# Transformer block on 8 cores: eps as an empty group of the variance aggregate, preparation ahead of x, filler products on TensorE

## The chip, the cores and the metric

One Trainium2 chip, all 8 of its cores, the same program on each. The metric is the device time of the slowest core in microseconds, as the median over runs. Each core works on two sequences of 256 tokens by 128 channels, called A and B in the program; the weights go whole to every core.

## The reference, cut to what matters

```python
# attention block on layer_norm(x), EMB = 128, 16 heads of 8, T = 256
h = layer_norm(x)
k, q, v = (pattention(h, K, V) for K, V in ((kK, kV), (qK, qV), (vK, vV)))
o = causal_sdpa(heads(q), heads(k), heads(v))
x = pattention(o, pK, pV) + x_in
a = pattention(layer_norm(x), fK, fV) + x      # pattention: softmax(scale * x @ K.T) @ V
x = x0 + _layernorm(a)
# feed-forward with weights quantized to -1, 0, 1 by their mean absolute value
h = relu(_layernorm(x) @ Wq1.T + b1)
out = x + _layernorm(h @ Wq2.T + b2)
# every layer norm: (x - mean) / sqrt(var + 1e-5)
```

## The kernel before

All work is written out by hand, engine by engine: each engine has a list of pieces, `in_order([...])`, and runs them strictly in that order; semaphores (`Track`) make a piece wait for the piece of another engine that it needs. Nothing is reordered at build time. A piece is named with its sequence (A or B), and mostly with a token tile t (0 or 1) of 128 tokens.

The stages of one sequence are these.

- **Opening.** VectorE takes statistics of x (`qkv_stats`), GpSimd makes the reciprocal root (`qkv_rstd`), VectorE normalises (`qkv_ln`), TensorE transposes (`qkv_ln_T`), ScalarE copies (`qkv_lnT`), TensorE makes the q, k, v logits (`qkv_logits`), VectorE takes maxima (`qkv_max`), ScalarE the exponentials (`qkv_exp`), VectorE sums and probabilities (`qk_rsum`, `qk_prob`). Then come transposes, the products with V, and a split of q and k in a high and a low part (`k_high`, `k_low` and so on) that DMAs stack in `strips`; those tiles are cleared first (`clear_strips`). TensorE starts with `warm`, WARM products of `ones` with itself in bank d of A. `ones` is written by VectorE.
- **Attention.** `row` makes scores of 4 groups of heads in four PSUM banks, `attn_max` takes their maxima (12 reductions of 128x512 per sequence on VectorE, in three pieces 0, 1, 2), `max_T` and a DMA (`move_max`) put the maxima into the strips, `col` makes the shifted scores transposed, `attn_exp` the exponentials (3 x 4 per sequence on ScalarE), `pv` the products with v.
- **Tails**, for each sequence and tile: normalise heads, project (`proj_...`), a layer norm, the second attention over fixed keys (`mix_...`), a layer norm, and the feed-forward (`z_...`, `up`, `down`, `ffn_...`). Each tail has four layer norms. In each, VectorE makes `bn_stats` and `bn_aggr`, GpSimd adds eps with a tensor_scalar (`p_var`, `m_var`, `z_var`, `u_var`, lines 434, 442, 450, 458) and raises to the power -0.5 with a second instruction that waits for the first, and VectorE uses the result.

Beside these, the quantization of the weights: ScalarE sums |W| (`weight_sums`), TensorE adds over partitions, VectorE makes the threshold, GpSimd compares and subtracts (`quantize`, twice). The result is first needed by `up`. GpSimd also makes a transpose identity, two masks for `row` and `col`, clears the v tiles (`clear_v`) and normalises the residual (`keep_x1`).

The table `USES` gives each step its PSUM banks out of eight (0 to 3 are a to d of A, 4 to 7 of B); a step waits for the last reader of the step that had its bank before (`await_bank`). Loads are issued by SyncE in a list of its own, on one queue; x of B is loaded by ScalarE's queue.

## Time and profile before

| | |
|---|---|
| median of 3 runs | 85.78 us (85.75 to 85.91) |
| time of the profiled execution | 85.12 us |
| its span, slowest core (core 0) | 83.2 us |
| spans of all cores | 80.8 to 83.2 us |
| busy of the span, core 0 | TensorE 78%, VectorE 63%, ScalarE 49%, GpSimd 42% |
| chain that ended last | TensorE 48%, VectorE 27% |

The span is the time from the first to the last instruction of a core; the time of the run has 1.9 us more around it. TensorE's granted clock is given as a share of 2.4 GHz: 1.00 is that level, 0.50 is 1.2 GHz. A float32 product of 128x128 is recorded as two matmul instructions, and is so counted in the profile's rows.

### The profile page before, as it was taken

To read this page: it belongs to the slowest core of one execution; us is meant where nothing else is said; L and a number is where in the kernel's file an instruction comes from. 1 tells how busy PE (TensorE), PEld (TensorE's weight loads), DVE (VectorE), ACT (ScalarE), POOL (GpSimd) and SP (SyncE) were. 2 spreads that over 40 slices of the span, in tenths; PEclk is the share of its full clock that TensorE was granted. 3 is DMA by queue.
4 is the path that set the end of the run, shared out by engine and by line. 5 is a ranking of instruction groups with operands and counts; after the bars stand their busy time and mean duration, and the time that the engine had idled before them with its cause. 6 is when DMAs were issued, how large, how long until landed. Compare 5 with 4: busy or idle time off the path is not lost.

```text
span 83.2 us, 1807 instructions; the slowest of 8 cores (80.8 to 83.2 us)
## 1 busy us (share of the span) xinstructions
PE 65.0 (78%) x625; PEld 48.0 (58%) x630; DVE 52.2 (63%) x161; ACT 41.2 (49%) x125; POOL 35.0 (42%) x67
## 2 busy tenths in 40 slices
PE   0089985626989994999999999998699789899700
PEld 0089951514766561675776665795259369699600
DVE  0344028899179798490799553488778686657560
ACT  4190039757701308259627569782484458281500
POOL 3048899000000029999990210048403333736440
PEclk9999999999555999999999999999999999999996
DMA  0868350007300046000000000000000000000112
GB/s 19 220 146 294 72 164 0 0 0 254 124 4 8 4 150 232 4 0 8 0 4 0 8 8 0 0 8 0 0 0 0 0 0 0 8 0 0 32 32 63
DMA packets 3480, 3.88 MB, mean 47 GB/s; under 512 B 464, under 2 KB 2832, under 8 KB 3472
## 3 DMA queue, kind: packets, MB, share of 16 engines
q1 hardware_dynamic: 3328, 3.64, 14.3%
q10 hardware_dynamic: 144, 0.13, 0.5%
q8 instruction: 5, 0.08, 0.4%
q14 instruction: 3, 0.02, 0.1%
HBM read 1.90 MB, written 0.26 MB: 26 GB/s over the span
## 4 chain that ended last, share of the span: by engine, by line
PE 48%; DVE 27%; issue 6%; POOL 6%; ACT 5%; DMA 3%; POOLq 1%; DVEq 0%; ACTq 0%
DVE a_nmax L683 9%; PE bank_d L826 7%; DMA x_in<-in_x 3%; PE bank_b L962 3%; PE bank_a L819 2%; PE bank_b L1057 2%; ACT q_exp L502 2%; PE bank_b L1009 2%; PE bank_d L935 2%; PE bank_c L875 2%; DVE q_nmax L637 2%; DVE m_nmax L730 2%; PE bank_a L856 1%; PE bank_b L916 1%; PE bank_a L1009 1%
## 5 line engine op out<-in xcount | busy, mean ns | idle before, releaser
L424 POOL TENSOR_SCALAR W_neg<-W_sb,W_nthr 128x512 f32<-128x512 f32 x2 | 4.0, 2004 | 16.2 <-DVE W_nthr L616 16.2
L826 PE MATMUL bank_d<-ones 128*128 128x128 f32 x24 | 5.5, 428 | 4.4 <-DVE ones L604 4.4
L826 PEld LDWEIGHTS bank_d<-ones 128*128 128x128 f32 x24 | 5.2, 332 | 4.4 <-DVE ones L604 4.4
L434 POOL TENSOR_SCALAR p_var<-p_mv 128x1 f32<-128x1 f32 x4 | 0.8, 191 | 14.7 <-DVE p_mv L722 14.6
L531 ACT ACTIVATE probs<-bank_d 128x512 f32<-128x512 f32 x9 | 5.6, 617 | 0.7 <-remote 0.5
L962 PE MATMUL bank_b<-probs,v_head 128*32 128x128 f32 x160 | 5.2, 275 | 0.2 <-DVE y L717 0.2
L683 DVE TENSOR_REDUCE a_nmax<-bank_c 128x2 f32<-128x512 f32 (+1 forms) x7 | 4.8, 682 | 0.5 <-PE bank_c L916 0.5
L683 DVE TENSOR_REDUCE a_nmax<-bank_b 128x2 f32<-128x512 f32 (+1 forms) x5 | 3.4, 683 | 2.4 <-PE bank_b L916 2.4
L683 DVE TENSOR_REDUCE a_nmax<-bank_a 128x2 f32<-128x512 f32 (+1 forms) x7 | 4.6, 682 | 0.4 <-remote 0.4
L962 PEld LDWEIGHTS bank_b<-probs,v_head 128*32 128x32 f32 x160 | 4.1, 109 | 0.9 <-ACT probs L531 0.6
L531 ACT ACTIVATE probs<-bank_a 128x512 f32<-128x512 f32 x5 | 3.1, 616 | 2.7 <-remote 2.7
L683 DVE TENSOR_REDUCE a_nmax<-bank_d 128x2 f32<-128x512 f32 (+1 forms) x5 | 3.4, 683 | 1.3 <-PE bank_d L916 1.3
L911 PE MATMUL bank_c<-strips 32*128 32x256 f32 (+1 forms) x18 | 4.1, 375 | 0.0
L935 PE MATMUL bank_d<-strips 32*128 32x128 f32 x36 | 4.0, 283 | 0.0
L426 POOL TENSOR_SCALAR W_pos<-W_sb,W_thr 128x512 f32<-128x512 f32 x2 | 4.0, 1997 | 0.0
L911 PE MATMUL bank_b<-strips 32*128 32x128 f32 (+1 forms) x14 | 3.7, 374 | 0.0
L911 PE MATMUL bank_a<-strips 32*128 32x256 f32 (+1 forms) x18 | 3.6, 377 | 0.2 <-DVE a_nmax L683 0.2
L911 PE MATMUL bank_d<-strips 32*128 32x128 f32 (+1 forms) x14 | 3.7, 358 | 0.0
L935 PEld LDWEIGHTS bank_d<-strips 32*128 32x128 f32 x36 | 3.2, 185 | 0.8 <-issue 0.4
L637 DVE TENSOR_REDUCE q_nmax<-bank_b 128x3 f32<-128x384 f32 x2 | 1.1, 547 | 3.9 <-PE bank_b L842 3.9
L875 PE MATMUL bank_c<-V_sb,vT_prob 128*128 128x128 f32 x8 | 1.7, 358 | 2.1 <-DVE vT_prob L658 2.1
L935 PE MATMUL bank_a<-strips 32*128 32x128 f32 x20 | 3.1, 289 | 0.1
(262 smaller groups left out, 223.8 us busy)
## 6 DMA issues: line engine op xcount, KB each, us to landing
strips<-kq_parts SPq DMA_DIRECT2D x6, 256.0 KB, 2.5
W_sb<-in_W SPq DMA_DIRECT2D x1, 512.0 KB, 6.1
pfV_sb<-in_pfV SPq DMA_DIRECT2D x1, 320.0 KB, 2.9
pfKT_sb<-in_pfKT SPq DMA_DIRECT2D x1, 256.0 KB, 4.9
out<-x_out SPq DMA_DIRECT2D x4, 64.0 KB, 1.6
...
```

Of the source, the lines that this page charges most:

```text
L424: nc.gpsimd.tensor_scalar(W_neg[:, i, :], W_sb[:, i, :], W_nthr[:, i:i + 1], 1.0, ALU.is_lt, ALU.mult)\
L426: nc.gpsimd.tensor_scalar(W_pos[:, i, :], W_sb[:, i, :], W_thr[:, i:i + 1], 1.0, ALU.is_gt, ALU.mult)\
L502: nc.scalar.activation(s.q_exp[:, t, i, :], (s.b, s.c)[t][:, i * NP:(i + 1) * NP], ACT.Exp, bias=s.q_nmax[:, t, i:i + 1], accum_out=s.q_su ...
L531: nc.scalar.activation(dst, bank_of(s, f"col{u}", g)[:].rearrange("p (a b) -> p a b", a=G), ACT.Exp)\
L637: nc.vector.tensor_reduce(s.q_nmax[:, t, :], (s.b, s.c)[t][:, 0:3 * NP].rearrange("p (a b) -> p a b", a=3), axis=AX.X, op=ALU.max, negate= ...
L683: nc.vector.tensor_reduce(s.a_nmax[:, t, g, js[0]:js[-1] + 1], bank_of(s, f"row{u}", g)[:].rearrange("p (a b) -> p a b", a=len(js)), axis= ...
L826: mm(A.d[:, 0:P], ones[:], ones[:], start=True, stop=True)
L875: last = mm(s.c[:, t * C:(t + 1) * C], s.vT_prob[:, t * P:(t + 1) * P], V_sb[:, 2, :], start=True, stop=True)
L911: mm(bank_of(s, f"row{u}", g)[:, n * keys:(n + 1) * keys], strip[:, 1, t * P:(t + 1) * P], strip[:, 0, 0:keys], start=n == 0, stop=False, ...
L935: last = mm(bank_of(s, f"col{u}", g)[:, j * P:(j + 1) * P], strip[:, 0, keys * P:(keys + 1) * P], strip[:, 1, t * P:(t + 1) * P], start=j ...
L962: last = mm(bank_of(s, f"out{t}")[32 * g:32 * g + 32, half * P:(half + 1) * P], v_rows[:, keys, at:at + 32], probs, start=(j, keys) == (0, ...
L1009: mm(tail_bank(s, t, "mix_logits")[:], s.fT[:, tile(t)], pfKT_sb[:, NP:NP + NF], start=True, stop=True)\
```

## The change

Six things change.

1. **Eps in the aggregate.** The statistics tiles of the tails become one tile of nine columns per layer norm: six that `bn_stats` writes, and three that GpSimd fills once, a group with count 0, mean 0 and a sum of squares of 128 eps. `bn_aggr` over nine columns then gives the variance with eps added, and the 16 tensor_scalar instructions on GpSimd go.
2. **Opening, before x.** VectorE writes `ones` and clears A's strips first; GpSimd makes the masks ahead of the first `qkv_rstd`.
3. **Loads.** W is issued right after x, the rest moves back; ScalarE's `weight_sums` moves ahead of all exponentials.
4. **Fillers on TensorE.** WARM is 15 instead of 12, and 24 products of `ones` are put between pieces: eight `fill_opening` into an unused half of bank d of A, and eight pieces `fill` of two products each, for which `USES` has a bank. Nobody waits for a filler's result.
5. **Order of the opening.** B's opening no longer interleaves with A's on ScalarE and VectorE; on TensorE both q and k of B are done ahead of `row` of A.
6. **Order of the rest.** Banks and order of all later pieces are new on all engines (the lists are too long to show; the pieces are the same).

```diff
+            s.tail_stats = own("tail_stats", [P, 4, NT, 9])
...
-            s.pool_tail = [track(f"pool_tail{t}_", ["var", "rstd", "mix_var", "mix_rstd", "z_var", "z_rstd",
-                                                    "u_var", "u_rstd"]) for t in range(NT)]
+            s.pool_tail = [track(f"pool_tail{t}_", ["rstd", "mix_rstd", "z_rstd", "u_rstd"]) for t in range(NT)]
...
-        WARM = 12
+        WARM = 15
...
-                (load_x, A), (load, KT_sb[:], KT, K_loaded), (load, b1_sb[:], b[:, 0:FC], b_loaded),
-                (load, pfKT_sb[:, NP:NP + NF], pfKT[:, NP:NP + NF], pf_loaded),
+                (load_x, A), (load, W_sb[:].rearrange("p a c -> p (a c)"), W, W_loaded), (load, KT_sb[:], KT, K_loaded),
                 (load, V_sb[:].rearrange("p a c -> p (a c)"), V, V_loaded),
...
+            def make_eps_group(s):
+
+                nc.gpsimd.memset(s.tail_stats[:, :, :, 6:8], 0.0).then_inc(*pool_prep.done(f"no_count{s.n}"))
+                nc.gpsimd.memset(s.tail_stats[:, :, :, 8:9], EPS * C).then_inc(*pool_prep.done(f"eps{s.n}"))
...
             def proj_rstd(s, t):
                 pool.wait_ge(*s.dve_tail[t].at("mv"))
-                nc.gpsimd.tensor_scalar(s.p_var[:, t:t + 1], s.p_mv[:, t, 1:2], 1.0, EPS, ALU.mult, ALU.add)\
-                    .then_inc(*s.pool_tail[t].done("var"))
-                pool.wait_ge(*s.pool_tail[t].at("var"))
-                nc.gpsimd.tensor_tensor(s.p_rstd[:, t:t + 1], s.p_var[:, t:t + 1], power[:, 0:1], ALU.pow)\
+                nc.gpsimd.tensor_tensor(s.p_rstd[:, t:t + 1], s.p_mv[:, t, 1:2], power[:, 0:1], ALU.pow)\
                     .then_inc(*s.pool_tail[t].done("rstd"))
...
-                nc.vector.bn_stats(s.p_stats[:, t, :], s.y1[:, t, :]).then_inc(*s.dve_tail[t].done("stats"))
+                nc.vector.bn_stats(s.tail_stats[:, 0, t, 0:6], s.y1[:, t, :]).then_inc(*s.dve_tail[t].done("stats"))
                 dve.wait_ge(*s.dve_tail[t].at("stats"))
-                nc.vector.bn_aggr(s.p_mv[:, t, :], s.p_stats[:, t, :]).then_inc(*s.dve_tail[t].done("mv"))
+                nc.vector.bn_aggr(s.p_mv[:, t, :], s.tail_stats[:, 0, t, :]).then_inc(*s.dve_tail[t].done("mv"))
...
+            def fill_opening(s):
+
+                mm(s.d[:, T:T + P], ones[:], ones[:], start=True, stop=True)
+
+            def fill(name, times):
+
+                await_bank(A, name)
+                for _ in range(times):
+                    mm(bank_of(A, name)[:, 0:P], ones[:], ones[:], start=True, stop=True)
```

GpSimd's queue from `power` on, behind the identity. Before:

```order
L371 MEMSET power 128x4
L401 TENSOR_SCALAR q_var0<-q_mv0 128x2
L405 TENSOR_TENSOR q_rstd0<-q_var0,power 128x2
L401 TENSOR_SCALAR q_var1<-q_mv1 128x2
L405 TENSOR_TENSOR q_rstd1<-q_var1,power 128x2
L411 TENSOR_SCALAR q_var0<-q_mv0 128x2
L414 TENSOR_TENSOR q_rstd0<-q_var0,power 128x2
L411 TENSOR_SCALAR q_var1<-q_mv1 128x2
L414 TENSOR_TENSOR q_rstd1<-q_var1,power 128x2
```

Now (`q_var` and `q_rstd` are the first layer norm, line 368 and 369 the new group):

```order
L364 MEMSET power 128x4
L368 MEMSET tail_stats0 128x8x2
L369 MEMSET tail_stats0 128x8
L368 MEMSET tail_stats1 128x8x2
L369 MEMSET tail_stats1 128x8
L372 MEMSET ident_bf 128x128
L374 AFFINE_SELECT ident_bf<-ident_bf 128x128
L377 MEMSET row_mask 128x512
L379 AFFINE_SELECT row_mask<-row_mask 128x512
L384 MEMSET col_mask 128x512
L386 AFFINE_SELECT col_mask<-col_mask 128x512
L399 TENSOR_SCALAR q_var0<-q_mv0 128x2
```

Four small memsets and both masks (which stood behind the first layer norms) now stand ahead of the first `q_var`.

ScalarE's queue from the clearing of B's strips on (`hT` is the transposed input, `W_abs` the absolute weights). Before:

```order
L478 ACTIVATE strips1<-ones 128x4x256 x2
L478 ACTIVATE hT0<-bank_a0 128x256
L478 ACTIVATE hT1<-bank_a1 128x256
L502 ACTIVATE q_exp0,q_sum0<-bank_b0,q_nmax0 128x128 x2
L502 ACTIVATE q_exp0,q_sum0<-bank_c0,q_nmax0 128x128 x2
L502 ACTIVATE q_exp1,q_sum1<-bank_b1,q_nmax1 128x128
L502 ACTIVATE q_exp0,q_sum0<-bank_b0,q_nmax0 128x128
```

Now:

```order
L464 ACTIVATE strips1<-ones 128x4x256 x2
L464 ACTIVATE hT0<-bank_a0 128x256
L464 ACTIVATE hT1<-bank_a1 128x256
L478 ACTIVATE W_abs,W_sums<-W_sb 128x512 x2
L488 ACTIVATE q_exp0,q_sum0<-bank_b0,q_nmax0 128x128 x2
L488 ACTIVATE q_exp0,q_sum0<-bank_c0,q_nmax0 128x128 x2
L488 ACTIVATE q_exp0,q_sum0<-bank_b0,q_nmax0 128x128
```

The two sums of |W| came behind the exponentials; now they stand ahead of the first. The exponentials of A, six of them, are together, and A's high parts follow without one of B between.

TensorE's queue from its start (`bank_d<-ones` are the warm and filler products, each two instructions in the profile). Before:

```order
L826 MATMUL bank_d0<-ones 128x128 x12
L819 MATMUL bank_a0<-ident,h_ln0 128x128 x2
L819 MATMUL bank_a1<-ident,h_ln1 128x128 x2
L842 MATMUL bank_b0<-KT_sb,hT0 128x384
L842 MATMUL bank_c0<-KT_sb,hT0 128x384
L842 MATMUL bank_b1<-KT_sb,hT1 128x384
L842 MATMUL bank_c1<-KT_sb,hT1 128x384
L819 MATMUL bank_a0<-ident,q_prob0 128x128 x2
L819 MATMUL bank_d0<-ident,q_prob0 128x128 x2
```

Now:

```order
L814 MATMUL bank_d0<-ones 128x128 x15
L807 MATMUL bank_a0<-ident,h_ln0 128x128 x2
L818 MATMUL bank_d0<-ones 128x128
L807 MATMUL bank_a1<-ident,h_ln1 128x128 x2
L818 MATMUL bank_d0<-ones 128x128
L840 MATMUL bank_b0<-KT_sb,hT0 128x384
L840 MATMUL bank_c0<-KT_sb,hT0 128x384
L818 MATMUL bank_d0<-ones 128x128
L840 MATMUL bank_b1<-KT_sb,hT1 128x384
L818 MATMUL bank_d0<-ones 128x128 x2
L840 MATMUL bank_c1<-KT_sb,hT1 128x384
L818 MATMUL bank_d0<-ones 128x128 x2
```

Fillers stand behind each of the first steps; the first logits have 16 products of `ones` ahead of B's transposes and one behind.

## Rows read from the trace of the kernel before

**Rows 1.** Spans of two of the cores, with their mean granted TensorE clock.
```profile
...
core 0: 83.2 us, clock 0.951
...
core 3: 80.8 us, clock 0.992
```

**Rows 2.** Stretches 20 to 28 us, of core 0 and of core 3.
```profile
core 0: us, PE busy (x) PEld busy (x) DVE busy (x) ACT busy (x) POOL busy (x), PEclk, DMA share, GB/s
20.00:24.00 4.00, 3.71 (x26) 2.92 (x28) 1.90 (x8) 1.98 (x6) 0.00 (x0) 0.55 0.36 130
24.00:28.00 4.00, 3.67 (x25) 2.46 (x23) 3.16 (x6) 0.38 (x1) 0.00 (x0) 0.59 0.03 8
...
core 3: us, PE busy (x) PEld busy (x) DVE busy (x) ACT busy (x) POOL busy (x), PEclk, DMA share, GB/s
20.00:24.00 4.00, 3.55 (x34) 2.43 (x33) 2.87 (x9) 2.15 (x7) 0.00 (x0) 1.00 0.25 84
```

**Rows 3.** Core 0 in order of time: start us, us, engine, line, operation.
```profile
...
4.38 5.49 PE L826 MATMUL bank_d<-ones 128*128 128x128 f32 x24 [4.38 <-DVE ones L604]
...
5.31 0.71 POOL L405 TENSOR_TENSOR q_rstd<-q_var,power 128x2 f32<-128x2 f32 x1 [0.15 <-POOL q_var L401]
...
10.86 0.88 PE L842 MATMUL bank_b<-KT_sb,hT 128*128 128x384 f32 x2 [0.34 <-ACT hT L478]
...
15.84 0.91 DVE L607 MEMSET strips<- 128x1024 f32 x1 [0.16 <-issue]
...
19.30 0.68 PE L875 MATMUL bank_c<-V_sb,vT_prob 128*128 128x128 f32 x4 [2.06 <-DVE vT_prob L658]
...
20.69 0.62 ACT L492 ACTIVATE W_abs<-W_sb 128x512 bf16<-128x512 f32 x1
...
21.82 0.19 ACT L492 ACTIVATION_READ_ACCUMULATOR W_abs<-W_sb 128x1 f32 x1
...
24.61 0.69 DVE L683 TENSOR_REDUCE a_nmax<-bank_a 128x4 f32<-128x512 f32 x1 [0.35 <-remote]
...
34.34 0.69 DVE L683 TENSOR_REDUCE a_nmax<-bank_d 128x4 f32<-128x512 f32 x1 [1.29 <-PE bank_d L916]
```

**Rows 4.** Core 3 in order of time.
```profile
...
10.01 0.88 PE L842 MATMUL bank_b<-KT_sb,hT 128*128 128x384 f32 x2 [0.35 <-ACT hT L478]
...
12.98 0.75 DVE L649 TENSOR_SCALAR q_prob<-q_exp,q_rsum 128x128 f32<-128x128 f32 x1
...
22.75 0.68 DVE L683 TENSOR_REDUCE a_nmax<-bank_a 128x4 f32<-128x512 f32 x1
...
31.88 0.69 DVE L683 TENSOR_REDUCE a_nmax<-bank_d 128x4 f32<-128x512 f32 x1 [1.29 <-PE bank_d L916]
```

**Rows 5.** Core 0 by stretch: columns as in rows 2.
```profile
...
38.91:79.10 40.19, 36.77 (x406) 27.79 (x407) 27.70 (x93) 23.38 (x73) 16.99 (x34) 1.00 0.01 3
79.10:83.20 4.10, 0.00 (x0) 0.00 (x0) 1.44 (x5) 0.00 (x0) 0.88 (x2) 0.84 0.17 48
```

**Rows 6.** Core 0 in order of time, GpSimd alone: the masks.
```profile
...
9.26 0.20 POOL L374 MEMSET ident_bf<- 128x128 bf16 x1
...
10.52 0.65 POOL L381 TENSOR_SCALAR_AFFINE_SELECT row_mask<-row_mask 128x512 bf16<-128x512 bf16 x1
...
13.25 0.52 POOL L386 MEMSET col_mask<- 128x512 bf16 x1
13.92 0.67 POOL L388 TENSOR_SCALAR_AFFINE_SELECT col_mask<-col_mask 128x512 bf16<-128x512 bf16 x1
```

**Rows 7.** DMA issues of the page: KB each, median us from issue to landing.
```profile
...
W_sb<-in_W SPq DMA_DIRECT2D x1, 512.0 KB, 6.1
```

**Rows 8.** GpSimd's groups by line: the variance step of one tail stage.
```profile
...
L434 POOL TENSOR_SCALAR p_var<-p_mv 128x1 f32<-128x1 f32 x4 | 0.8, 191 | 14.7 <-DVE p_mv L722 14.6
```

**Rows 9.** Core 0, the chain that ended last: start us, us, what.
```profile
...
55.89 0.80 POOL x L419
```

More of the change, by code:

```diff
@@ new lines, in build_block @@
+                (A, "ln_T:1", (3,)), (B, "att_T:1", (1,)), (A, "mix_logits:1", (7,)), (B, "o_T:1", (4,)),
+                (B, "ln_T:0", (6,)), (A, "fill1", (0,)), (B, "logits:1", (2,)), (B, "mix_logits:0", (5,)),
+                (B, "prob_T:1", (3,)), (A, "fill2", (1,)), (B, "out:1", (4,)), (A, "mix_prob_T0:1", (6,)),
+                (A, "fill7", (0,)), (A, "mix_prob_T1:1", (2,)), (A, "mix_out:1", (7,)), (B, "ln_T:1", (3,)),
+                (B, "mix_prob_T0:0", (1,)), (B, "mix_prob_T1:0", (6,)), (B, "mix_logits:1", (0,)), (A, "z_T:0", (4,)),
@@ L881, in await_bank @@
                 owner, name, at = user_before(s, step, g)
+                if name.startswith("fill"):
+                    return
                 if name in "abcd":
@@ L1061, in _ @@
             in_order([
-                (warm,), (qkv_ln_T, A), (qkv_ln_T, B), (qkv_logits, A, 0), (qkv_logits, A, 1), (qkv_logits, B, 0),
-                (qkv_logits, B, 1), (k_prob_T, A), (q_prob_T, A), (k, A), (q, A), (v_prob_T, A), (v, A), (k_prob_T, B),
-                (v_prob_T, B), (k, B), (v, B), (row, A, 0), (weight_sums,), (q_prob_T, B), (row, A, 1), (max_T, A, 0),
-                (q, B), (row, A, 2), (col, A, 0), (max_T, A, 1), (row, B, 0), (pv, A, 0), (col, A, 1), (att_T, A, 0),
@@ new lines, in _ @@
+                (q_prob_T, A), (k, A), (q, A), (v_prob_T, A), (v, A), (fill, "fill6", 2), (k_prob_T, B), (q_prob_T, B),
+                (weight_sums,), (v_prob_T, B), (k, B), (q, B), (row, A, 0), (row, A, 1), (v, B), (max_T, A, 0),
+                (row, A, 2), (fill, "fill5", 2), (fill, "fill4", 2), (col, A, 0), (max_T, A, 1), (row, B, 0),
+                (col, A, 1), (pv, A, 0), (col, A, 2), (att_T, A, 0), (row, B, 1), (o_T, A, 0), (max_T, B, 0),
+                (pv, A, 1), (row, B, 2), (proj_logits, A, 0), (pv, A, 2), (col, B, 0), (proj_prob_T, A, 0),
@@ new lines, in _ @@
+                (att_T, A, 1), (max_T, B, 1), (proj_out, A, 0), (fill, "fill3", 2), (o_T, A, 1), (pv, B, 0),
+                (proj_logits, A, 1), (mix_ln_T, A, 0), (att_T, B, 0), (col, B, 1), (proj_prob_T, A, 1),
+                (mix_logits, A, 0), (o_T, B, 0), (col, B, 2), (mix_prob_T, A, 0, 0), (proj_logits, B, 0),
+                (mix_prob_T, A, 0, 1), (proj_out, A, 1), (mix_out, A, 0), (proj_prob_T, B, 0), (pv, B, 1),
+                (proj_out, B, 0), (pv, B, 2), (mix_ln_T, A, 1), (att_T, B, 1), (mix_logits, A, 1), (o_T, B, 1),
@@ new lines, in _ @@
+                (mix_ln_T, B, 0), (fill, "fill1", 2), (proj_logits, B, 1), (mix_logits, B, 0), (proj_prob_T, B, 1),
+                (fill, "fill2", 2), (proj_out, B, 1), (mix_prob_T, A, 1, 0), (fill, "fill7", 2), (mix_prob_T, A, 1, 1),
+                (mix_out, A, 1), (mix_ln_T, B, 1), (mix_prob_T, B, 0, 0), (mix_prob_T, B, 0, 1), (mix_logits, B, 1),
+                (z_T, A, 0), (mix_out, B, 0), (up, A, 0, 0), (mix_prob_T, B, 1, 0), (mix_prob_T, B, 1, 1),
+                (up, A, 0, 1), (z_T, A, 1), (mix_out, B, 1), (up, A, 1, 0), (down, A, 0), (up, A, 1, 1), (z_T, B, 0),
@@ L1082 @@
+                (down, A, 1), (up, B, 0, 0), (z_T, B, 1), (up, B, 0, 1), (up, B, 1, 0), (up, B, 1, 1), (down, B, 0),
+                (down, B, 1), (fill, "fill0", 2)])
 def kernel(L0_attn_x, L0_attn_qK, L0_attn_qV, L0_attn_kK, L0_attn_kV, L0_attn_vK, L0_attn_vV, L0_attn_pK, L0_attn_pV,
```

174 lines of the change are left out of this document (73 added, 101 removed).

## The prediction

> **What bounds the kernel now.** I read the list of the cores first. All run the same program, but core 0 takes 83.2 us at a mean granted clock of 0.951 and core 3 takes 80.8 us at 0.992 [rows 1]. The stretches say where: from 20 to 28 us core 0 has 0.55 and 0.59 of the clock, that is mostly the 1.2 GHz level, while core 3 has 1.00 [rows 2]. Just ahead, TensorE of core 0 had stood idle for 2.06 us, until 19.30 [rows 3]. The timelines give what it costs. The reduction that opens `attn_max` of B starts at 34.34 on core 0 and at 31.88 on core 3 [rows 3, 4]: 2.46 us, and the spans differ by 2.4, so nothing of it is won back.
>
> The timeline of core 0 shows the opening as a chain of short steps with idle between them. `ones` waits for x, so the 24 records of `warm` begin only at 4.38 and end at 9.87, and the first logits start at 10.86 [rows 3]. On core 3, where those records run faster, they start at 10.01 [rows 4]. VectorE clears A's strips at 15.84 in two memsets of 0.91, right in the chain. From the first reduction of B on (34.34) it takes 48.9 us to the end, on core 3 as well (80.8 - 31.88 = 48.9). That second part is bound by TensorE: from 38.91 to 79.10 it is busy 36.77 of 40.19 us, idle 3.4, at a clock of 1.00; a tail of 4.1 us follows [rows 5].
>
> **The change part by part.** I follow a core at full clock, in microseconds of the span. Waits of 0.04 to 0.16 between engines are in the steps.
>
> *Opening, to the first logits.* VectorE needs nothing for `ones`, so TensorE starts near 1.0 instead of 4.38. Its 30 records take 5.2 to 6.9 (0.17 to 0.23 each; core 0's 24 took 5.49), to 6.2 to 7.9. GpSimd now has four small memsets and both masks ahead of x. The masks took 9.26 to 11.17 (with `ident_bf`) and 13.25 to 14.59, together 3.25 us [rows 6]; the memsets cost at least nothing and at most 0.2 each, what 128x128 of `ident_bf` takes, and I take 0.5 for the four. From the end of `power` near 1.5 GpSimd is free at 5.2. Before, its first power step began at 5.31, 0.15 behind a variance step of 0.19, so the first variance began near 4.97. So 0.25 is lost there, but A now comes first. A's root is ready at 6.3, B's at 7.4, B's normalised tile at 8.0, its transposes and one filler (0.21) end at 8.5, and the first logits start there: 2.4 earlier than 10.86 on core 0, 1.5 than 10.01 on core 3. The two clears now lie under the wait for x. Bounds of masks and clears together: 0 if VectorE's memsets and GpSimd's do not disturb each other; 1.8 (two of 0.91) if they queue. No row has two memsets side by side; the nearest is a `q_prob` of core 3 that took 0.75 beside a GpSimd memset, and there it was VectorE that waited, not GpSimd [rows 4]. So I take 0. The Trainium skill, page "SBUF — State Buffer", section "Who interferes with whom", says that a VectorE instruction with at most one SBUF input outside its two-port modes does not contend with GpSimd; by that the sum keeps this 0, and by the other bound it would be 1.8 longer.
>
> *W and its sums.* W is issued at 1.2 instead of 3.05. It took 6.1 us from issue to landing, behind several other loads [rows 7]; now only x is ahead of it, so at the very latest it lands at 7.3. ScalarE reaches the sums at 8.8, behind B's copy, and they take 1.32 (20.69 to 22.01) [rows 3], to 10.15. A's first maximum is there at 10.0, so the move costs 0.2 here and takes 1.3 out of B's chain.
>
> *To the first `attn_max` of A.* Exponentials of A at 0.35 each from 10.2; the probabilities of the second tile at 12.3. `clear_v` lies beside them again, so 0.3 more, somewhat under what core 3's 0.75 has over the usual 0.28 [rows 4]. Transposes 12.6, high parts 14.3 and 14.8, low parts to 15.6 (no clears between). B's exponentials run from 15.2 to 17.3, its probabilities are ready at 17.6, its q and k products start at 18.3 and end at 19.3, `row` of A starts behind them, and VectorE is free for it after B's low part at 20.2. So `attn_max` A starts at 20.3, against 24.61 and 22.75 [rows 3, 4].
>
> *To `attn_max` of B.* The twelve reductions of A go at 0.60 apart, 7.2 us, to 27.5 (before, q's low part, the threshold and slow score products lay between). Then `max_T` and `row` of B: 1.3 idle, as at 34.34. New is that `row` of B has bank 6 behind `v_out` of B, which VectorE does after those twelve: 0.3 more. B starts at 29.1: 5.2 earlier than core 0's 34.34, 2.8 earlier than core 3's. One fill pair each of `fill5` and `fill4` (0.43) lies in TensorE's waits for these reductions and costs nothing; on a busy TensorE the two would cost 0.86.
>
> ScalarE now does `max_T` A 1 ahead of the first four exponentials, which go some 2 us later against the reductions; but TensorE has `col` A 1 at the same place as before, since it waits for the same DMA, and ScalarE catches up within `attn_exp` A 2. I cost it at nothing; if it were not hidden it would cost 2.
>
> *Second part, 48.9 us.* (a) The removed variance steps are 0.19 long [rows 8] plus 0.08 of wait, 0.27 each. Six of the sixteen stand on the chain (from 55.04 to 79.73, the last in the tail): 1.6. The aggregate over nine columns instead of six costs 0 to 0.02 each. (b) `keep_x1` of B, 0.80 on the chain at 55.89 ahead of a variance step [rows 9], is now long done, since the threshold and with it `quantize` come some 10 us earlier: up to 0.8. (c) Fillers: `fill3`, `fill1`, `fill2`, `fill7`, four pairs, 1.7 of TensorE's time; the last, `fill0`, stands behind everything. (d) What (a) and (b) can give is capped by TensorE: 3.4 of idle, of which the fillers take 1.7 if all fall in idle time; if none does they cost 1.7. I take (a) and (b) as 2.4, less half the fillers 0.85, less 0.25 for what the cap takes: -1.3. Bounds: -2.0 and +1.7.
>
> *Sum.* Against the profiled core: 83.2 - 5.2 - 1.3 = 76.7 us of span, with 1.9 around it 78.6, against its 85.12. The median of the runs shown lies 0.66 above that execution; I keep the offset less a little, since some of it may be the clock: **79.1 us**, 6.7 less than 85.78.
>
> **The rivals.**
>
> *The clock is lost once more in the opening.* The fillers are there between the logits and up to `q_prob_T`; but `v` of A still waits for a copy, about 1.1 us of idle after 14.7, and there is idle before the logits. For it: before, even a core of the same program kept the clock and others not. Against: idle was 2.06 at 19.30, and the 16 records of the opening's fillers and the earlier start leave no gap so long. Price 2.0 to 2.4 on the slowest core: 81.3.
>
> *The second part gives back.* Four pairs and a new order on five strict queues, on the engine that has 3.4 idle in 40. For it: [rows 5]. Against: the removed steps shorten just the waits that make that idle. From -1.3 to +1.7: up to 82.1, typically 81.
>
> *The opening gains less,* because masks, W or a wait I have not seen hold A back: 1.8 for the queued memsets: 80.9.
>
> *The second part gives all its idle.* -2.0 there and the full loss of the clock gone from the median too: 77.6.
>
> *Slower: the clock falls in the second part.* Denser work on all eight cores; at 1.2 GHz each microsecond of TensorE's work costs another one, so from 6.7 of its 36.8 us at that level the gain is gone, and with 8 the time is 87. Against it: the row of that part has 1.00 throughout [rows 5]. The Trainium skill, page "TensorE: Matmul & The Clock Gate", section "Part 1: The HAM clock gate", tells of a current limit that takes a whole die to 13/16 when three of its cores run dense products; 36.77 us would become 45.3, 8.5 more, and the time 87.6. By that rule this dense part should have shown it already, and the trace does not agree.
>
> **How the numbers follow.** Forecast as summed, within 77.9 to 80.4: 0.62. Clock lost once: 0.13. Second part gives back: 0.10. Opening gains less: 0.05. All idle gone: 0.06. Slower: 0.03, and 0.01 for no difference. The range reaches over all the faster cases but their ends: 77.3 to 82.0. A measurement of this kernel tells about 0.2% from no change; faster by more than that 0.96, within it 0.01, slower 0.03.
>
> **What would show it.** Right: the products of `ones` from about 1 us, the first logits of A near 8.5, the two sums of |W| before the first exponential without a wait on a DMA; the first reduction of A near 20.3 and of B near 29.1; a clock of 1.00 between 10 and 60 us on every core; GpSimd's `p_rstd` directly behind `p_mv`; TensorE idle below 3.4 in the 40 us before its last product. Wrong: `q_rstd` waiting behind masks beyond 5.5, a slice at half clock in the opening, or TensorE waiting for a piece behind which another is ready, above all ScalarE's late first exponentials.

## The result, and the profile after

The changed kernel takes **79.97 us** (median of 4 runs, 79.86 to 81.99); the kernel before, on the same chip, takes 85.77. The ratio is 0.932, with a 95% interval of 0.929 to 0.935. On a second chip it was 79.92 (6 runs, 79.73 to 80.19), a ratio of 0.933 (0.930 to 0.936). The forecast was 79.1 in 77.3 to 82.0. In some runs a core shows a lower mean clock than the others and the time is some microseconds longer, and the ratios are taken without them: in that of 81.99 it is core 3, with 0.948 and a span of 80.2 us where the others have at most 78.2.

The profiled execution took 79.86 us; its slowest core has a span of 78.1. First the list of the cores, which answers to [rows 1]:

```profile
core 3: 77.8 us, clock 0.996
core 4: 78.1 us, clock 0.997
core 7: 77.1 us, clock 1.000
```

The spread of 80.8 to 83.2 has shrunk to 77.1 to 78.1. Next the timeline of core 4 (start, duration, engine, line, output and inputs, count, and in brackets the idle time before and what ended it), which answers to [rows 3, 4, 6]:

```profile
5.19 0.71 POOL L403 TENSOR_TENSOR q_rstd<-q_var,power 128x2 f32<-128x2 f32 x1 [0.15 <-POOL q_var L399]
8.35 0.81 PE L840 MATMUL bank_b<-KT_sb,hT 128*128 128x384 f32 x2
8.61 0.62 ACT L478 ACTIVATE W_abs<-W_sb 128x512 bf16<-128x512 f32 x1
9.83 0.35 ACT L488 ACTIVATE q_exp<-bank_b,q_nmax 128x128 f32<-128x128 f32 x1
10.93 1.21 DVE L637 TENSOR_SCALAR q_prob<-q_exp,q_rsum 128x128 f32<-128x128 f32 x2
11.04 0.95 POOL L392 MEMSET v_head<- 128x1024 f32 x1
12.59 0.44 PE L807 MATMUL bank_a<-ident,q_prob 128*128 128x128 f32 x2 [0.37 <-DVE q_prob L637]
16.12 0.68 PE L873 MATMUL bank_c<-V_sb,vT_prob 128*128 128x128 f32 x4 [1.20 <-DVE vT_prob L646]
...
20.71 0.69 DVE L671 TENSOR_REDUCE a_nmax<-bank_b 128x4 f32<-128x512 f32 x1 [0.56 <-remote]
...
29.68 0.69 DVE L671 TENSOR_REDUCE a_nmax<-bank_a 128x4 f32<-128x512 f32 x1 [1.19 <-PE bank_a L916]
```

The first root starts at 5.19 and the first logits at 8.35 (forecast 5.2 and 8.5). W's sums begin at 8.61 without a wait for the load. A's first reduction is at 20.71 (forecast 20.3), B's at 29.68 (forecast 29.1; before 34.34 on core 0). Then the two stretches that answer to [rows 5]: from just behind the first product of `row` B 1 (34.34) to the end of the last product of `down`, and the tail. The columns are the stretch, its length, busy time and count of each engine, the granted clock, the share of the DMA engines, GB/s.

```profile
34.41:73.35 38.94, 37.85 (x424) 29.42 (x427) 28.44 (x95) 23.22 (x72) 8.21 (x15) 1.00 0.02 5
73.35:78.10 4.75, 0.42 (x4) 0.23 (x3) 1.34 (x5) 0.00 (x0) 0.62 (x2) 0.95 0.11 30
```

The first stretch is 38.94 us, 39.01 from the first product on, where it was 40.19: -1.2. TensorE is idle for 1.1 us of it in place of 3.4, at a clock of 1.00. (The new order puts slightly other pieces between these two points, so the experiments below start from B's first reduction.) But the tail, from which a step of 0.27 was taken, is 4.75 us where it was 4.10. Its rows:

```profile
73.70 0.20 DVE L766 BATCH_NORM_AGGREGATE u_mv<-tail_stats 128x2 f32<-128x9 f32 x1
73.97 0.56 POOL L447 TENSOR_TENSOR u_rstd<-u_mv,power 128x1 f32<-128x1 f32 x1 [0.57 <-DVE u_mv L766]
74.16 1.19 SPq L340 DMA_DIRECT2D out<-x_out  x2
74.64 0.35 DVE L740 SCALAR_TENSOR_TENSOR x_out<-u_ln,u_rstd,x 128x128 f32<-128x128 f32 x1 [0.25 <-POOL u_rstd L447]
```

The root stands directly behind the aggregate, and the last store is issued at 75.0. What is late comes behind that: the view of the tensor `out` gives, for the four stores, the time from issue to landing. In the kernel before it was 1.5, 1.6 and 1.6 (least, median, most) on core 0. Here, on core 4, it is

```profile
DMA to landing us min/median/max: 1.6/1.7/2.6
```

and the longest is the last one, for which the end waits. On the eight cores the longest is 2.0 to 2.7.

### The profile page after: what moved, and what is told of

Same layout as the page of the kernel before. It is cut to its first block, busy times and chain, and to the rows that moved or that the text cites. A ratio compares the mean times of both kernels' runs of the same rounds, so it can differ in the third digit from the quotient of the medians.

```text
span 78.1 us, 1902 instructions; the slowest of 8 cores (77.1 to 78.1 us)
## 1 busy us (share of the span) xinstructions
PE 67.1 (86%) x679; PEld 51.4 (66%) x684; DVE 53.1 (68%) x161; ACT 40.9 (52%) x125; POOL 31.6 (40%) x55
## 4 chain that ended last, share of the span: by engine, by line
PE 46%; DVE 21%; ACT 9%; POOL 8%; issue 6%; DMA 3%; POOLq 1%; another core or an unknown queue 1%; DVEq 0%
DVE a_nmax L671 12%; PE bank_d L935 3%; PE bank_a L807 3%; DMA strips<-nmaxT 3%; PE bank_c L962 3%; PE bank_c L1057 3%; PE bank_b L807 3%; PE bank_d L807 3%; ACT probs L517 3%; PE bank_b L1009 2%; PE bank_a L1043 2%; POOL q_rstd L403 2%; PE bank_a L824 2%; PE bank_a L854 2%; ACT W_abs L478 2%
## 5 line engine op out<-in xcount | busy, mean ns | idle before, releaser
L432 POOL TENSOR_TENSOR p_rstd<-p_mv,power 128x1 f32<-128x1 f32 x4 | 2.2, 558 | 20.9 <-DVE p_mv L710 20.9
L442 POOL TENSOR_TENSOR z_rstd<-z_mv,power 128x1 f32<-128x1 f32 x4 | 2.2, 548 | 6.6 <-DVE z_mv L756 6.6
L671 DVE TENSOR_REDUCE a_nmax<-bank_b 128x4 f32<-128x512 f32 (+1 forms) x6 | 4.1, 682 | 0.6 <-remote 0.6
L517 ACT ACTIVATE probs<-bank_c 128x512 f32<-128x512 f32 x6 | 3.7, 610 | 0.5 <-remote 0.5
L447 POOL TENSOR_TENSOR u_rstd<-u_mv,power 128x1 f32<-128x1 f32 x4 | 2.2, 551 | 3.5 <-DVE u_mv L766 3.5
L824 PE MATMUL bank_a<-ones 128*128 128x128 f32 x24 | 3.5, 276 | 0.0
L935 PE MATMUL bank_c<-strips 32*128 32x128 f32 x24 | 3.3, 283 | 0.2 <-DVE a_nmax L671 0.2
L962 PE MATMUL bank_c<-probs,v_head 128*32 128x128 f32 x96 | 3.2, 276 | 0.0
L437 POOL TENSOR_TENSOR m_rstd<-m_mv,power 128x1 f32<-128x1 f32 x4 | 2.2, 548 | 2.6 <-DVE m_mv L734 2.6
L417 POOL TENSOR_SCALAR x<-x_in,q_mv,q_rstd 128x128 f32<-128x128 f32 x4 | 3.1, 789 | 0.1
```

The source lines that it names most:

```text
L417: nc.gpsimd.tensor_scalar(s.x1[:, t, :], s.x_in[:, t, :], s.q_mv[:, t, 0:1], s.q_rstd[:, 0, t:t + 1], ALU.subtract, ALU.mult).then_inc(*s. ...
L517: nc.scalar.activation(dst, bank_of(s, f"col{u}", g)[:].rearrange("p (a b) -> p a b", a=G), ACT.Exp)\
L671: nc.vector.tensor_reduce(s.a_nmax[:, t, g, js[0]:js[-1] + 1], bank_of(s, f"row{u}", g)[:].rearrange("p (a b) -> p a b", a=len(js)), axis= ...
L824: mm(bank_of(A, name)[:, 0:P], ones[:], ones[:], start=True, stop=True)
L935: last = mm(bank_of(s, f"col{u}", g)[:, j * P:(j + 1) * P], strip[:, 0, keys * P:(keys + 1) * P], strip[:, 1, t * P:(t + 1) * P], start=j ...
L962: last = mm(bank_of(s, f"out{t}")[32 * g:32 * g + 32, half * P:(half + 1) * P], v_rows[:, keys, at:at + 32], probs, start=(j, keys) == (0, ...
```

## The experiments

Eleven further kernels ran, and the changed one once more. They ran on three chips, on which the kernel before took 85.67 to 85.77 us, so that medians can be compared. I compare landmarks of the timelines as well, since each belongs to one part of the change. The table gives the slowest core of the profiled execution (for the third row core 0, since its slowest core had lost its clock): first logits, A's first reduction, B's first reduction, from there to the end of the last `down` product, and the tail.

| kernel | median us | logits | A | B | B to `down` | tail | span |
|---|---|---|---|---|---|---|---|
| before | 85.7 | 10.86 | 24.61 | 34.34 | 44.75 | 4.11 | 83.2 |
| changed | 79.97 | 8.35 | 20.71 | 29.68 | 43.65 | 4.75 | 78.1 |
| changed, variance in two steps | 82.16 | 8.36 | 20.73 | 29.70 | 45.08 | 5.28 | 80.1 |
| changed, no VectorE waits for the group | 79.06 | 8.36 | 20.77 | 29.75 | 43.68 | 3.70 | 77.1 |
| before with the epsilon group | 84.24 | 11.15 | 24.92 | 34.71 | 43.80 | 3.93 | 82.4 |
| before with 12 fillers | 83.66 | 11.47 | 23.80 | 32.94 | 44.74 | 4.09 | 81.8 |
| before with the preparation | 79.77 | 8.33 | 19.86 | 29.01 | 44.75 | 4.09 | 77.8 |
| before with both | 79.82 | 8.31 | 19.85 | 29.00 | 44.74 | 4.15 | 77.9 |

From B to `down` the cores differ little: 44.74 to 44.85 before, 43.25 to 43.65 in the changed kernel. Its tail is 4.12 to 4.84 over the cores, where it was 4.09 to 4.11.

**Without the last filler pair.**

```diff
-                (down, B, 1), (fill, "fill0", 2)])
+                (down, B, 1)])
```

> The changed kernel without its last pair of filler products (fill0, issued behind the last down projection). Theory T: the last store lands 2.6 us after its issue in the changed kernel, where it took 1.6 before, because something that comes with the longer program of TensorE (its last instructions being fetched) meets the store; without the pair the landing returns to about 1.6 us and the span falls by about 1.0, to 77.1; the median is then near 79.0. Rival R1: the landing belongs to the new order of the last rows, not to the pair; the landing stays at 2.6 and the time stays within 0.2 us of the changed kernel's. Rival R2: the pair keeps the clock up for the last down products; it stands behind them, so nothing is expected of it.

79.76 us (6 runs, 79.41 to 80.23). The last landing stays at 2.2 to 3.1 on the eight cores. Theory T fell, R1 stands so far.

**The variance back in two steps.**

```diff
-    nc.gpsimd.tensor_tensor(s.p_rstd[:, t:t + 1], s.p_mv[:, t, 1:2], power[:, 0:1], ALU.pow)
+    nc.gpsimd.tensor_scalar(s.p_var[:, t:t + 1], s.p_mv[:, t, 1:2], 1.0, EPS, ALU.mult, ALU.add)
+    ...
+    nc.gpsimd.tensor_tensor(s.p_rstd[:, t:t + 1], s.p_var[:, t:t + 1], power[:, 0:1], ALU.pow)
```

> The changed kernel with the variance again in two steps on GpSimd (variance plus epsilon, then the power), the aggregate over two groups; all else as changed. Theory of the prediction: 0.27 us for each of the steps that stands on a chain, six of sixteen, so +1.6 us, of which 0.27 in the last tail; the time is 81.2 to 81.6. Rival R1: in the new order most of the chains are covered by other rows' products (TensorE is busy 37.24 of 38.33 us there), so that only the last tail's 0.27 and one more show: +0.3 to +0.5, 80.3 to 80.5. Rival R2: GpSimd, which now has sixteen instructions more, holds back other rows: over +2.

82.16 us (7 runs, 81.78 to 84.37), about 2.2 more than the changed kernel. The landmarks up to B are the same to 0.03, B to `down` is 44.99 to 45.38 on the seven cores that kept the clock in place of 43.25 to 43.65, some 1.7 more, and the rest lies in the tail. So R2's size, though the opening is untouched: in the new order the steps cost more than the 1.6 of the forecast. Whether R2's reason holds, GpSimd holding back other rows, was not examined.

**Without the 24 fillers.**

```diff
-    (warm,), (qkv_ln_T, A), (fill_opening, A), (qkv_ln_T, B), (fill_opening, A), (qkv_logits, A, 0),
+    (warm,), (qkv_ln_T, A), (qkv_ln_T, B), (qkv_logits, A, 0),
```

(and so for all others)

> The changed kernel without any of its 24 filler products; the 15 opening products on the zeroed tile stay. Theory of the prediction: the fillers stand where TensorE waits anyway or cost their own 0.14 us each, and are what keeps the granted clock at 1.00 between the opening and the first scores. If that is so, the granted clock falls on at least one core in the gap ahead of A's second reduction (as before's core 0, 0.55 and 0.59 between 20 and 28 us), and the run is 1.5 to 4 us longer: 81.5 to 84. Rival R1: the clock stays at 1.00 without them, since the earlier opening alone keeps the gaps short; then the time falls by what the late fillers cost, up to 0.85 us: 79.1 to 80.0. Rival R2: only the clock of the opening changes (under 10 us), where it costs some 0.5 us.

85.7 us (85.19 to 89.77 in 12 runs), ratio 1.001 (0.996 to 1.006) to the kernel before: **the whole gain is gone.** The price is above what any theory had: all eight cores of the profiled execution lost the clock at some time, with means of 0.869 to 0.966. The stretches of core 3, its slowest:

```profile
7.50:12.00 4.50, 3.26 (x12) 1.64 (x10) 2.58 (x6) 4.05 (x18) 4.16 (x7) 1.00 0.38 113
12.00:16.00 4.00, 3.04 (x10) 1.97 (x10) 2.05 (x9) 1.49 (x6) 0.18 (x1) 0.71 0.00 0
16.00:20.00 4.00, 3.04 (x13) 2.92 (x14) 2.84 (x13) 2.83 (x14) 0.00 (x0) 0.50 0.56 199
20.00:24.00 4.00, 4.00 (x39) 2.57 (x39) 3.35 (x9) 0.77 (x2) 3.29 (x2) 0.94 0.03 6
24.00:28.00 4.00, 2.68 (x27) 1.59 (x30) 4.00 (x7) 0.27 (x1) 3.92 (x4) 0.92 0.20 69
28.00:32.00 4.00, 4.00 (x34) 2.28 (x30) 1.86 (x5) 1.22 (x4) 3.92 (x4) 0.50 0.36 132
32.00:36.00 4.00, 4.00 (x43) 2.31 (x45) 2.48 (x4) 1.85 (x4) 1.66 (x3) 0.50 0.01 2
```

It falls to the 1.2 GHz level twice, in the opening and again in A's scores. Each time TensorE had just waited, and products took longer from there on:

```profile
12.59 0.44 PE L806 MATMUL bank_a<-ident,q_prob 128*128 128x128 f32 x2 [1.57 <-DVE q_prob L636]
13.59 1.10 PE L853 MATMUL bank_a<-qkT_prob,V_sb 128*128 128x256 f32 x2 [0.35 <-ACT qkT_prob L463]
...
26.99 0.32 PE L934 MATMUL bank_d<-strips 32*128 32x128 f32 x1 [0.70 <-DVE a_nmax L670]
```

(1.10 us for the pair that takes 0.67 at full clock.) The length of one wait does not tell whether the clock falls. Core 0 of this kernel waited 1.72 us for the same transposes and kept 1.00 until 26.6. In the kernel before, core 3 stood idle for 2.02 us at the place of core 0's 2.06 [rows 3] and kept 1.00, while core 5 fell to 0.50 at 16.5, behind a wait of 1.40:

```profile
18.80 0.68 PE L875 MATMUL bank_c<-V_sb,vT_prob 128*128 128x128 f32 x4 [2.02 <-DVE vT_prob L658]
14.97 0.44 PE L819 MATMUL bank_a<-ident,q_prob 128*128 128x128 f32 x2 [1.40 <-DVE q_prob L649]
```

So these runs show that in the new order the fillers hold the clock, and not which wait loses it.

**The kernel before with the epsilon group alone.**

```diff
-                (x1_rstd, A), (x1_rstd, B), (make_row_mask,)
+                (x1_rstd, A), (x1_rstd, B), (make_eps_group, A), (make_eps_group, B), (make_row_mask,)
...
+                dve.wait_ge(*pool_prep.at("eps1"))
```

(the wait in `proj_o`; statistics, aggregates and roots as in the change)

> The kernel before with the epsilon group alone: the tails' aggregates over three groups, one power on GpSimd in place of two steps, four small memsets behind the x statistics on GpSimd. Theory of the prediction: 0.27 us on each chain that binds, six of sixteen, -1.6 us in the second part, and nothing in the opening: 84.1 to 84.3 against 85.8. Rival R1: the old order's second part hides them, only the last tail's 0.27 shows: 85.3 to 85.6. Rival R2: rows arrive earlier and meet another order of waits; the time is up to 0.5 slower. It also shows the last store's landing: 1.6 us if the 2.6 of the changed kernel comes from its order or fillers, 2.6 if from the shorter final chain.

84.24 us, ratio 0.986 (0.979 to 0.992): -1.4, near the prediction's theory. B to `down` is 43.79 or 43.80 on all eight cores in place of 44.75, so 0.95 there, but the tail is 3.93 to 4.18 where it was 4.09 to 4.11, though a step of 0.27 is gone from it. The landings of the stores were 1.8 to 2.1 at most: between the two kernels. And the page has a fourth packet of instructions on DMA queue 14, where the kernel before has three. That led to the next theory.

**The changed kernel once more.**

> The changed kernel as it is, so that the others of this chip can be set beside it. Both theories: 79.7 to 80.1 us, the fourth packet of instructions on DMA queue 14 between the two last stores, and the last store landing 2.3 to 2.7 us after its issue.

79.92 us (79.73 to 80.19): four packets on queue 14, and last landings of 2.2 to 2.8 us.

**Without VectorE's waits for the group.**

```diff
             def qkv_ln(s):
-
-                dve.wait_ge(*pool_prep.at("eps1"))
                 dve.wait_ge(*s.pool_ln.at("rstd"))
```

> The changed kernel without the two waits of VectorE for the epsilon group (it stands long before the first aggregate that reads it; VectorE waits for a later memset of GpSimd anyway). Without them the packet moves back behind the last store, whose landing goes from 2.3 to 2.7 us after its issue to 1.6, and the time falls by 0.6 to 1.0 us, to 79.0 to 79.3. Rival R1: the instructions are those of GpSimd or TensorE, whose programs this leaves alone: packet and landing stay, and the time is within 0.1 of the changed kernel's. Rival R2: the late landing has nothing to do with the packet but with all cores ending together: the packet moves and the landing stays.

**79.06 us** (6 runs, 78.93 to 81.81), ratio 0.923 (0.920 to 0.927), 0.86 less than the changed kernel on the same chip. Theory F stands. The queue's line of the page, changed kernel (queue, kind, packets, MB, share):

```profile
q14 instruction: 4, 0.03, 0.2%
```

and without the waits:

```profile
q14 instruction: 3, 0.02, 0.1%
```

The end of the changed kernel on core 4, in stretches:

```profile
74.85:75.35 0.50, 0.00 (x0) 0.00 (x0) 0.14 (x1) 0.00 (x0) 0.00 (x0) 1.00 0.45 131
75.35:75.85 0.50, 0.00 (x0) 0.00 (x0) 0.00 (x0) 0.00 (x0) 0.00 (x0) 1.00 0.15 16
75.85:76.35 0.50, 0.00 (x0) 0.00 (x0) 0.00 (x0) 0.00 (x0) 0.00 (x0) 1.00 0.42 123
76.35:76.85 0.50, 0.00 (x0) 0.00 (x0) 0.00 (x0) 0.00 (x0) 0.00 (x0) 1.00 0.00 0
76.85:77.35 0.50, 0.00 (x0) 0.00 (x0) 0.00 (x0) 0.00 (x0) 0.00 (x0) 1.00 0.03 8
```

131 GB/s for half a microsecond is one store of 64 KB. The next half has 16 GB/s, which is 8 KB that no store accounts for: the fourth packet. Then come 123, some 61 KB of the last store, and only a microsecond later, at 8 GB/s, its last 4 KB, a sixteenth of it. The share of the DMA engines in the packet's half microsecond, 0.15 of sixteen engines, is 1.2 us of one engine's time. So the packet held one of the sixteen DMA engines for a microsecond, and the store's last sixteenth moved behind it. The same end without the waits:

```profile
74.85:75.35 0.50, 0.00 (x0) 0.00 (x0) 0.02 (x1) 0.00 (x0) 0.00 (x0) 1.00 0.45 131
75.35:75.85 0.50, 0.00 (x0) 0.00 (x0) 0.00 (x0) 0.00 (x0) 0.00 (x0) 1.00 0.17 53
75.85:76.35 0.50, 0.00 (x0) 0.00 (x0) 0.00 (x0) 0.00 (x0) 0.00 (x0) 1.00 0.27 78
76.35:76.85 0.50, 0.00 (x0) 0.00 (x0) 0.00 (x0) 0.00 (x0) 0.00 (x0) 1.00 0.00 0
```

Both stores are complete at 76.35, and the 8 KB come at 78.0, behind the span's end (76.9), as in the kernel before. The view of `out` has 1.5 to 1.6 for every store on all eight cores.

**Eight waits more.**

```diff
-                dve.wait_ge(*pool_prep.at("eps1"))
+                for _ in range(5):
+                    dve.wait_ge(*pool_prep.at("eps1"))
```

> The changed kernel with ten waits of VectorE for the epsilon group in place of two, eight instructions more in the opening, each 0.03 to 0.06 us on an engine that waits for x there. Theory F: the packet of instructions comes some eight instructions of VectorE earlier, 1.5 to 2.5 us, between the stores of A and of B, where it delays none on the end's chain: the last landing is 1.6 us and the time falls by 0.3 to 1.0, or the packet hits the first store of B, which nothing waits for. Rival R1 (other engine): packet, landing and time unchanged within 0.2.

79.12 us (4 runs, 79.03 to 83.84), ratio 0.924: ten more waits than the kernel above, and the same time. The packet is still the fourth of four, but it now comes between 74.5 and 75.0, a microsecond earlier, before the data of either B store moves:

```profile
74.50:75.00 0.50, 0.00 (x0) 0.00 (x0) 0.46 (x2) 0.00 (x0) 0.00 (x0) 1.00 0.05 16
75.00:75.50 0.50, 0.00 (x0) 0.00 (x0) 0.02 (x1) 0.00 (x0) 0.00 (x0) 1.00 0.42 125
75.50:76.00 0.50, 0.00 (x0) 0.00 (x0) 0.00 (x0) 0.00 (x0) 0.00 (x0) 1.00 0.20 59
```

The longest landings are 1.6 to 1.8, and the share of 0.05 makes the packet 0.4 us of one engine's time in place of 1.2. It is VectorE's count of instructions that sets where the packet comes, and the place between the two stores costs most. The traces of all kernels agree. VectorE's list has 187 recorded instructions without the waits and 189 with two, and ten waits are recorded as six instructions, 193, so that the packet moved by less than the 1.5 to 2.5 us expected. The five kernels with 187 have the packet behind the end, and the eight with 189 to 193 have it before. The counts of TensorE (729 to 780) and GpSimd (70 to 86) do not sort them. R2 of the run before has fallen too: the cores end together in all of these.

**Without the late filler pairs** (`fill3`, `fill1`, `fill2`, `fill7`, `fill0`).

> The changed kernel without the five pairs of fillers from A's tails on (fill3, fill1, fill2, fill7, fill0); the opening's eight and fill6, fill5, fill4 stay. Theory of the prediction: these pairs cost TensorE half their time, 0.85 us, and hold no clock that was ever seen to fall there (1.00 in every core's slices from 30 us on): 0.3 to 0.85 faster than the changed kernel, 79.1 to 79.6. Rival R1: the pairs lie in idle time and cost nothing: within 0.2. Rival R2: they hold the clock in the gaps of the tails: a slice below 1.00 behind 45 us on some core, and 0.5 to 2 us slower, 80.5 to 82.

80.24 us (79.82 to 82.2), against 79.92. B to `down` is 43.27 to 43.52 on the cores that kept the clock, as with them. R1: they cost nothing and, as far as four runs tell, give nothing. In one run core 3 lost its clock between 30 and 40 us, while the shifted scores of A and the scores of B were made; the profile has that run:

```profile
30.00:35.00 5.00, 4.30 (x66) 3.27 (x66) 2.03 (x4) 2.73 (x6) 2.02 (x3) 0.60 0.02 4
35.00:40.00 5.00, 5.00 (x61) 2.94 (x60) 2.49 (x6) 2.49 (x6) 0.00 (x0) 0.72 0.00 0
```

It then needed 46.49 us from B to `down`. The late pairs are not what is missing there: core 4 of the kernel with the variance in two steps, which has all 24 fillers, shows 0.61 and 0.70 in the same two stretches.

**Without the opening's eight fillers.**

```diff
-                (warm,), (qkv_ln_T, A), (fill_opening, A), (qkv_ln_T, B), (fill_opening, A), (qkv_logits, A, 0),
+                (warm,), (qkv_ln_T, A), (qkv_ln_T, B), (qkv_logits, A, 0),
```

> The changed kernel without the eight single fillers of the opening (between the logits and up to the transposes of A's probabilities); the pairs fill6, fill5, fill4 and the late ones stay. Without all 24 the time is 85.7 and every core shows a clock below 1.00 between 10 and 40 us; without the late five pairs nothing was lost. Theory H1: the opening's eight are what holds the clock from 10 to 20 us; without them some cores show 0.5 there and the slowest loses 2 to 4 us: 82 to 84. Theory H2: the pairs behind `v` and behind `row` of A (fill6, fill5, fill4) are what counts, and this kernel stays at 80 to 80.5, with 1.00 on every core from 10 to 20 us.

81.45 us (80.51 to 81.52). Three cores of the profiled execution show 0.50 from 15 to 20 us and are 1 to 2 us behind the others; the rest kept 1.00, with waits as long (1.7 us ahead of the same transposes). H1 in kind, below its lowest price. From 25 us on no core of that execution fell, where six of eight did without all fillers, so `fill6`, `fill5` and `fill4` are what held the second of the two places.

**The kernel before with twelve fillers.**

```diff
-    (q_prob_T, A), (k, A), (q, A), (v_prob_T, A), (v, A), (k_prob_T, B),
+    (q_prob_T, A), (k, A), (q, A), (v_prob_T, A), (fill_opening, B), (fill_opening, B),
+    (fill_opening, B), (fill_opening, B), (v, A), (k_prob_T, B),
```

(and the opening's eight at their places)

> The kernel before with twelve fillers in its opening alone: the eight of the change at the same places, and four between the transposes of A's third probabilities and the product that waits for them (the 2.06 us of idle on core 0). Theory H1: they hold the clock in the old order too; all cores show 1.00 from 15 to 28 us, and all finish like core 3, whose span was 80.8 against 83.2: 83.3 to 83.7 against 85.7. Rival R1: the clock falls all the same, some other gap being the one that counts: 85.5 to 85.9. Rival R2: the fillers delay the chain on a core that had kept the clock, by up to twelve times 0.14: 84.5 to 87.

83.66 us (83.35 to 83.73), ratio 0.980 (0.971 to 0.988). All cores show 1.00 from the start to 70 us: H1. That is the price of the clock alone, 2.1.

**The kernel before with the preparation alone.**

```diff
-                (qkv_stats, B), (make_ones,), (qkv_stats, A), (qkv_ln, A), (qkv_ln, B), (qkv_max, A, 0),
+                (make_ones,), (clear_strips, A), (qkv_stats, A), (qkv_stats, B), (qkv_ln, A), (qkv_ln, B), (qkv_max, A, 0),
...
-                (make_ident,), (qkv_rstd, A), (qkv_rstd, B), (x1_rstd, A), (x1_rstd, B), (make_row_mask,), (clear_v, A),
+                (make_ident,), (make_row_mask,), (make_col_mask,), (qkv_rstd, A), (qkv_rstd, B), (x1_rstd, A), (x1_rstd, B),
...
-        WARM = 12
+        WARM = 15
```

> The kernel before with the preparation of the opening alone: `ones` and A's clears first on VectorE and A's statistics ahead of B's, both masks ahead of the roots on GpSimd, 15 opening products in place of 12. No fillers, no epsilon group, W where it was, the old order of everything behind. Theory of the prediction: the first logits come at 8.5 in place of 10.0 to 10.9, and what was 1.8 us of clears in A's chain is gone; at full clock 1.5 to 3.0 less. Without fillers the clock is lost at least as before: 83 to 84.5 against 85.7. Rival R1 (what the changed kernel without fillers suggests): the earlier opening makes longer gaps ahead of and behind the logits, the clock falls on more cores and longer, and the time is 85.2 to 88.

**79.77 us** (79.71 to 79.95), ratio 0.936 (0.926 to 0.945): as fast as the whole change (0.932), without a filler, without the epsilon group and in the old order. Both theories were wrong: the clock is 1.00 on all eight cores up to 70 us, and B's first reduction is at 29.01. The slowest core:

```profile
12.08 0.44 PE L819 MATMUL bank_a<-ident,q_prob 128*128 128x128 f32 x2 [0.93 <-DVE q_prob L649]
13.09 0.67 PE L856 MATMUL bank_a<-qkT_prob,V_sb 128*128 128x256 f32 x2 [0.35 <-ACT qkT_prob L478]
15.31 0.68 PE L875 MATMUL bank_c<-V_sb,vT_prob 128*128 128x128 f32 x4 [0.90 <-DVE vT_prob L658]
19.86 0.69 DVE L683 TENSOR_REDUCE a_nmax<-bank_a 128x4 f32<-128x512 f32 x1 [0.52 <-PE bank_a L916]
```

Its waits behind the logits are 0.93 and 0.90, where the changed kernel without fillers has 1.57 and 0.99 on its core 3, and before had 1.24 and 2.06 on core 0 (the second in [rows 3]). That shorter waits are the reason for the kept clock is likely, and not shown: without fillers a core of the changed kernel fell behind one of 0.70 us.

**The kernel before with both.**

> The kernel before with both: the preparation of the opening and the twelve fillers. If the two parts need each other, the clock is 1.00 everywhere and the time is that of the kernel with the fillers alone less 1.5 to 2.5: 81 to 82.3. If the preparation gives nothing by itself (ScalarE's sums of |W| and the late W still stand in B's chain), it is within 0.5 of it. Rival: the old order behind loses the clock in another gap and the time is 83.5 to 85.5.

79.82 us (4 runs, 79.67 to 81.31), ratio 0.935. With the preparation the fillers give nothing and cost nothing.

## Why the prediction was right, and where it was not

**Right: what bounds, and the opening.** The 5.2 us up to B's first reduction came as 4.66, and the preparation alone gives 5.33 (34.34 to 29.01). The runs part it: the fillers alone hold the clock and give 2.1 (85.75 to 83.66), and the preparation on top of them 3.8 more (to 79.82), the shorter chain. Each landmark of that chain came within 0.6 of the forecast. Up to VectorE's last low part of B it was within 0.1 (20.14 for 20.2); the next step missed, since A's first reduction then waited 0.56 more for TensorE's scores and came at 20.71 for 20.3. Masks and clears lie side by side undisturbed (0.52 and 0.64 for the row mask, 0.91 for each clear, all as before), as the sum had it with its 0. But for the clock the prediction named fillers and earlier start together; in the old order the preparation alone holds it, and in the new one the fillers are needed. It also read core 0's wait of 2.06 as the place of the loss, and core 3 had the same wait and lost nothing.

**The memset beside the probabilities was mis-sized.** The forecast put 0.3 for `clear_v` beside `q_prob`. The view of `q_prob` on VectorE, from 11.0 to 11.5 us, has both at over a microsecond (shortest, median and longest in ns, starts), where the next one has 286 ns:

```profile
L637 DVE TENSOR_SCALAR q_prob<-q_exp,q_rsum x2: 1007/1075/1143, 10.9 to 11.1; 128x128 f32<-128x128 f32 x2
```

They end at 12.07 and 12.14, just behind GpSimd's memset of `v_head` (11.04 to 11.99), and the pair took 1.21 us where another pair takes 0.48 (at 16.12). So it cost 0.7. That the transposes still came at 12.59, for a forecast of 12.6, is luck: A's first exponential, put at 10.2, came 0.4 earlier. With GpSimd's old order of the clears (the kernel with the preparation alone) they are over at 11.2, `q_prob` starts at 11.30, and the transposes come at 12.08 in place of 12.59. The Trainium skill, page "SBUF — State Buffer", section "Who interferes with whom", says that of a VectorE `tensor_scalar` in a two-port mode and a GpSimd instruction whichever issues first has the ports for its whole length, and the other waits. The trace agrees that one waits for the end of the other: the memset kept its 0.95, and VectorE's two ended just behind it. It does not settle who issued first, since the first `q_prob` is recorded at 10.93, 0.11 before the memset.

**Not borne out: the move of W's sums.** The step was that it costs 0.2 and "takes 1.3 out of B's chain". A's first exponential is indeed not later (9.83; 9.84 with the sums left behind). But B's first reduction comes at 29.68 with W and the new order and at 29.01 without them, A's at 20.71 and 19.86. The early W, B's opening behind A's and both of B's products ahead of `row` of A together make B 0.67 later on the slowest cores (about 1 on most others), not 1.3 earlier; part of it is the `clear_v` above. What the move of the sums is worth by itself, and what the order costs, was not separated. The new order also has longer waits of TensorE, and there the fillers count: taken out, they cost 1.5 (the opening's eight) and 5.7 (all), while in the old order with the preparation twelve of them are worth nothing.

**The second part: the sum right, its terms not.** -1.3 was forecast for it with the tail, and it came as -1.1 up to `down` and +0.64 in the tail, -0.46 in all. Without the packet (tail 3.70 in place of 4.11) it is -1.1 - 0.4 = -1.5. (a) The epsilon group alone gave 1.4 where 1.6 was forecast; in the new order the removed steps are worth about 2.2. (b, c) The late fillers, put at 0.85, cost nothing that four runs show. And with the variance in two steps the new order is slower than the old (44.99 to 45.38 against 44.74 to 44.85), though the fillers cost nothing, so what was put down to `keep_x1` as a gain of up to 0.8 is no net gain: order and banks take 0.3 or more back.

**Failed: the tail.** The prediction has no term for the group's two waits on VectorE, which cover no time, and follows the tail's chain only to the last store's issue. What they cost is 0.86 us, by where a packet of instructions falls. The list of what would show it wrong had nothing of the kind. The last store's landing was in the trace of before, at 1.6, and I took it as fixed.

**The rivals.** Clock lost once more: in 1 of the 4 runs of the changed kernel and in none of the 6 on the second chip, at +2, which is the rival's price. But the rival spoke of the opening. Where the core of that run fell is not recorded, and the two profiled executions of sister kernels with such a core have it between 30 and 40 us, at about 3 us on the core. Such a core appears in single runs of four further kernels in the new order: in 2 of 7 (variance in two steps), 1 of 6 and 1 of 4 (no waits, ten waits) and 1 of 4 (no late fillers). So the second part can lose the clock too, for a small part of its length; as a slower kernel, the last rival's case, it did not come. The Trainium skill, page "TensorE: Matmul & The Clock Gate", section "Part 1: The HAM clock gate", tells of 13/16 for a die with three cores at dense products; the trace of the changed kernel does not agree, with TensorE busy 37.85 of 38.94 us at 1.00 on core 4 and 1.00 in the stretches from 30 to 70 us on all eight cores.

**The forecast of 79.1** lies 0.9 below 79.97, and it is that near in part by luck. The packet makes 1.05 of it (tail 4.75 against 3.70; 0.86 in the medians), the opening 0.54. Two misses the other way take 0.7 off again: the second part gave 0.2 more than forecast, and what lies around the span, up to the median, is 0.5 less than I had kept (79.97 - 78.1 = 1.87, against 2.4).

**Not tried.** The parts of the preparation one by one: `ones` and clears, masks, A's statistics first, 15 products in place of 12. And the preparation with the epsilon group in the old order. From its two parts, 79.77 and the 1.43 that the group gives (85.67 to 84.24), an estimate is 78.3, with the packet's place open again. The best that ran is the changed kernel without VectorE's waits, 79.06.
